# Sinkhorn attention: who takes the column peaks off the scores, and in how many exponentials

### What does this kernel compute?

```python
# 128 sequences of 128 tokens, 64 features, 4 heads of 16
scores = einsum('bhid,bhjd->bhij', q, k) * SCALE
sT = swapaxes(scores, -2, -1)
rotated = 0.5 * ((cos + sin) * scores + (cos - sin) * sT)
quantum = rotated + 0.1 * einsum('bhid,bhjd->bhij', q, q) * ent
mixed = (1.0 - g) * scores + g * quantum
la = mixed / tau
for _ in range(5):
    la = la - logsumexp(la, axis=-1, keepdims=True)
    la = la - logsumexp(la, axis=-2, keepdims=True)
la = la - 0.5 * (logsumexp(la, axis=-1, keepdims=True) + logsumexp(la, axis=-2, keepdims=True))
attn = exp(la)
out = einsum('bhij,bhjd->bhid', attn, v)
```

### What does the change do?

In the j,i orientation the column peaks are no longer the exponential's bias. TensorE adds them beforehand, right after they are known, by two matmuls of an identity against the peaks broadcast over 128 columns each (256 columns in a matmul, one matmul for each PSUM bank). The j,i half of a unit, four sequences, then goes through one exponential over 512 elements in place of four over 128. The i,j orientation is as it was. bcast(t, n) gives an access of [P, m, n] that repeats each element n times.

```diff
@@ ScalarE, exp(k, parity, n) @@
-                        for ji, (t, peaks) in enumerate(((k_ij, rmax), (k_ji, cmax))):
-                            for i in range(2):
-                                for m in range(2):
-                                    ins = e.activation(t[parity][:, h, 4 * half + 2 * i + m, :],
-                                                       pair_rows(n, m, ji)[:, i * S:(i + 1) * S], ACT.Exp,
-                                                       bias=peaks[:, n % 2, m, i:i + 1],
-                                                       accum_out=row_sums[:, h, 4 * half + 2 * i + m:4 * half + 2 * i + m + 1] if ji == 0 else None)
+                        for i in range(2):
+                            for m in range(2):
+                                b = 4 * half + 2 * i + m
+                                e.activation(k_ij[parity][:, h, b, :], pair_rows(n, m, 0)[:, i * S:(i + 1) * S], ACT.Exp,
+                                             bias=rmax[:, n % 2, m, i:i + 1], accum_out=row_sums[:, h, b:b + 1])
+                        ins = e.activation(k_ji[parity][:, h, 4 * half:4 * half + 4, :].rearrange(
+                            "p (i m) t -> p m i t", m=2), both_rows(n, 1), ACT.Exp)
                         ins.then_inc(s.exped, 1)
@@ TensorE, shift(k, n, peaks, ready, along, done) @@
                         e.wait_ge(ready, G(k) * UNITS + n + 1)
+                        if along:
+                            for m in range(2):
+                                e.matmul(pair_rows(n, m, 1), one_ident[:], bcast(peaks[:, n % 2, m], S),
+                                         start=False, stop=True, skip_group_check=True)
                         for m in range(2):
                             for i in range(2):
                                 mm = e.matmul(pair_rows(n, m, 1 - along)[:, i * S:(i + 1) * S],
```

### Where does the old version spend its time?

One profiled execution on the slowest core, in us unless ns is written; L12 is line 12 of the kernel. 1 busy time (PEld: TensorE's weight loads), 2 busy tenths in 40 slices (PEclk: granted clock), 3 DMA queues, 4 the chain that ended last, 5 costly groups with the idle time before them and its releaser, 6 DMA issues. The chain is left out here.

```text
span 3986.8 us, 139385 instructions
## 1 busy us (share of the span) xinstructions
PE 3487.8 (87%) x50593; PEld 2256.2 (57%) x50593; DVE 2539.2 (64%) x4872; ACT 2810.2 (70%) x6343; POOL 2183.7 (55%) x3042
## 2 busy tenths in 40 slices
PE   5888989898889888988899989488888888599999
PEld 3555555555555555555555555267777777344443
DVE  5877777777777777777777777345555554422222
ACT  2788878888888788878888888356666664266665
POOL 3666666666666666666666664225555544333333
PEclk7999999999999999999999999599999999699999
DMA  3322222232222322222233222000000000133332
GB/s 96 92 83 83 85 86 85 85 87 82 82 83 86 87 83 82 86 82 85 85 87 87 85 84 60 1 3 3 3 3 3 3 3 3 38 69 74 68 75 61
DMA packets 247584, 250.56 MB, mean 63 GB/s; under 512 B 42320, under 2 KB 242384, under 8 KB 242896
## 3 DMA queue, kind: packets, MB, share of 16 engines
q1 hardware_dynamic: 247120, 244.29, 22.2%
HBM read 138.81 MB, written 105.38 MB: 61 GB/s over the span
## 5 line engine op out<-in xcount | busy, mean ns | idle before, releaser
L404 DVE TENSOR_REDUCE mx<-scores 128x8 bf16<-128x1024 f32 x768 | 937.9, 1221 | 524.0 <-PE scores L698 516.0
L574 ACT ACTIVATE prob<-scores 128x512 f32<-128x512 f32 x768 | 457.8, 596 | 234.8 <-PE scores L716 222.9
L577 ACT ACTIVATE prob<-biased 128x512 f32<-128x512 f32 x768 | 485.0, 631 | 187.9 <-DVE biased L414 186.4
L528 POOL TENSOR_TENSOR rstd<-var,minus_half 128x4 f32<-128x4 f32 x384 | 394.8, 1028 | 291.7 <-DVE var L481 291.5
L414 DVE TENSOR_TENSOR biased<-scores,bias 128x512 f32<-128x512 f32 x768 | 522.2, 680 | 0.0
L733 PE MATMUL attended<-prob,v 128*32 128x128 f32 x12288 | 497.0, 280 | 13.6 <-issue 12.8
L710 PE MATMUL scores<-neg_ident,mx 128*128 128x128 bf16 x6144 | 479.8, 221 | 1.4 <-DVE mx L404 1.4
L698 PE MATMUL scores<-right,left 32*128 32x128 f16 x6144 | 305.4, 217 | 191.1 <-ACT prob L574 138.2
L1664 ACT ACTIVATE m_hid<-m_bank,m_b 128x512 f32<-128x512 f32 x512 | 324.0, 683 | 204.5 <-PE m_bank L1625 204.5
L716 PE MATMUL scores<-bias,ident 128*128 128x512 f16 x1536 | 461.2, 382 | 0.0
L733 PEld LDWEIGHTS attended<-prob,v 128*32 128x32 f32 x12288 | 290.4, 109 | 191.1 <-issue 110.9
(11 more groups left out here) (267 smaller groups left out, 7021.4 us busy)
## 6 DMA issues: line engine op xcount, KB each, us to landing
q_image<-qt SPq DMA_DIRECT2D x768, 128.0 KB
left<-q_image SPq DMA_DIRECT2D x384, 128.0 KB, 2.1
right<-q_image SPq DMA_DIRECT2D x384, 128.0 KB, 2.3
m_gate_rows<-gates_dram SPq DMA_DIRECT2D x64, 512.0 KB, 6.2
out<-x_sb SPq DMA_DIRECT2D x8, 512.0 KB, 3.8
moe_w_sb<-moe_w SPq DMA_DIRECT2D x1, 1024.0 KB, 6.5
hid<-mlp SPq DMA_DIRECT2D x1, 768.0 KB, 4.8
bias<-c_bias SPq DMA_DIRECT2D x2, 256.0 KB, 3.1
```

The lines of the kernel that those rows point to most:

```text
L404: e.tensor_reduce(mx[:, 2 * (pair % 2):2 * (pair % 2) + 2, :], pairs_ps[:, pair % 2].rearrange("p h (b t) -> p h b t", t=S), AX.X, ALU.max ...
L528: e.tensor_tensor(rstd[:], var[:], c.minus_half[:, 0:GB], ALU.pow).then_inc(rooted, 1)
L574: e.activation(prob[:, 2 * pair + 1, :], score_ps[(2 * pair + 1) % SBANKS][:], ACT.Exp, scale=SCALE).then_inc(s.exped, 1)
L577: e.activation(prob[:, 2 * pair, :], biased[:, pair % 2, :], ACT.Exp, scale=SCALE).then_inc(s.exped, 1)
```

### What were the times without the change?

| | |
|---|---|
| time, median of 3 | 3987.13 us (3985.83 to 3989.28) |
| the profiled execution's own time, and its span | 3988.61 us, 3986.8 us |
| the Sinkhorn stage in the span | about 2550 to 3420 us |
| a full round, from one round's first scores (2901.49) to the next one's (2952.54) | 51.05 us |
| busy in one round's 51 us window: TensorE, VectorE, ScalarE, GpSimd | 44.58, 30.15, 31.46, 25.92 us |
| exponentials i,j in that window | 32, 364 ns each, and 32 reads of the accumulator, 201 ns |
| exponentials j,i in that window | 32, 389 ns each |
| TensorE's granted clock in that window | 1.00 |

### What did the forecast say?

The slot's last engine was taken to set the pace: VectorE in six slots, the copied sums in two, TensorE in about two. Sixteen rounds lose 2.4 us, the filling round returns 1.5, leaving 1 us: 3987 us, range 3974 to 4000.

### Faster or slower?

The edit hardly moved the run time (-0.26%).

| | before | after |
|---|---|---|
| time, median (lowest to highest) | 3987.13 us (3983.6 to 3989.28, 9 runs) | 3977.66 us (3970.3 to 3979.46, 9 runs) |
| ratio | 1 | 0.9974, 95% interval 0.9964 to 0.9984 |
| span of the profiled execution | 3986.8 us | 3977.0 us |

The kernel became faster by 0.26%. The time lies in the forecast range. But the forecast's likeliest case, with 0.54, was a change within 0.2%, and it gave 0.22 to a kernel that is faster by more than that.

What follows compares the result with a forecast made beforehand.

Steps and rivals of the forecast that it cites:

- the forecast range: Time of the whole kernel: 3974 to 4000 us, around a predicted 3987 us.
- the forecast's likeliest case: Whole kernel: time within 0.2% of before, chance 0.54, against 0.22 for faster and 0.24 for slower.
- the two added matmuls: In front of TensorE in a slot: two of 256 columns estimated at 0.25 us, from 0.32 us for four of 128.
- the single exponential: On ScalarE in a slot: 0.54 us over 512 elements against 0.99 us for four, some 0.45 us less.
- The net from the first matmul of the shift to the copied sums: ScalarE's chain in a slot: gains only 0.2 us net, as the matmuls stand before the exponentials.
- TensorE's own queue: About two slots of a round where neither wait shows: TensorE sets the pace, each loses 0.25 us.
- VectorE's row peaks arrive last: Six slots of a round, weight loads waiting 4.9 us: added work is swallowed and the gain not seen.
- two slots wait for the copied sums: Two slots of a round, weight loads waiting 1.8 us: these gain about 0.15 and 0.2 us.
- A usual round: Sum of one round's slots: 0.5 - 0.35 = 0.15 us lost.
- sixteen rounds were counted as usual ones: Rounds with exponentials beside a scaling pass: 0.15 us lost in each of 16, 2.4 us in all.
- the copied sums gate most slots: Strongest case for faster: net 0.2 us comes back in 8 x 16 slots, 26 us, time 3961 us; no separate chance.
- The filling round: The one round before the sixteen, ScalarE setting the pace in most units: gives back about 1.5 us.

### Why was the prediction near in time and missed the gain?

**The main cause.** The kernel became faster (3987.13 to 3977.66 us, ratio 0.9974) because ScalarE's shorter work counts in the rounds in which the pipeline fills. With the change in the first four of the sixteen sets alone the kernel took 3977.39 us against 3985.29 before, with the change in the last twelve alone 3986.12. A round does the scaling passes of one set, in slots t = 1 to 10, and makes the K matrices (the exponentials) of the next set, in eight units; the first round, called -1, only makes K. In the traces the first four rounds, -1 to 2, gave back 1.50, 2.16, 1.25 and 0.24 us, 5.15 in all, and a usual round went from 51.06 to 51.11 us. What the medians differ by beyond that is open (see below).

**The prices in a slot.** The prediction put the two added matmuls at 0.25 us, and they moved TensorE on by 0.23. It put the single exponential at 0.54 us from its start to the next instruction, in place of 0.99 for the four, and it was 0.53. The net from the first matmul of the shift to the copied sums was to be 0.2 us, and was 2.81 - 2.57 = 0.24. At full clock these held.

**Which engine sets the pace in a usual round.** The prediction said that in about two slots TensorE's own queue does, each losing 0.25 us: slots t = 5 and t = 8 went from 4.69 to 4.91 and from 4.61 to 4.83 us. It said that where VectorE's row peaks arrive last nothing changes: t = 6 and t = 7 went by -0.07 and +0.07. It said that two slots wait for the copied sums and gain 0.15 and 0.2: t = 9 gained 0.03 and t = 10 gained 0.35, so the split between them was wrong and the sum, 0.38 against 0.35, near. A usual round was to lose 0.15 us, and lost 0.05.

**The step that failed: sixteen rounds were counted as usual ones.** The prediction read the waits in the window from 2897 to 2948 us, where all side work of the neighbouring sets is running, and multiplied by 16. Only fifteen rounds have exponentials beside scaling passes, as the first of the sixteen sets is made in round -1 and the last round makes none; that alone is worth 0.15 us of its sum. The larger part is that rounds 0 to 2 are not usual ones: the side work is partly absent there. In the kernel before VectorE was busy for 19.05 us of round 0 and GpSimd for 5.36, against 30.21 and 25.98 in round 3 (windows from one round's start to the next; busy us of TensorE, its weight loads, VectorE, ScalarE and GpSimd):

```profile
2596.88:2644.83 47.95, 40.95 (x862) 32.17 (x862) 19.05 (x41) 26.52 (x114) 5.36 (x4) 0.97 0.01 3
2743.23:2794.28 51.05, 44.64 (x967) 36.93 (x967) 30.21 (x79) 31.46 (x124) 25.98 (x19) 1.00 0.01 3
```

So in rounds 0 and 1 most slots wait for the copied sums. The waits of the weight loads in 2600 to 2690 us (total, times, longest) show it, in the kernel before:

```profile
PEld a_bank L1500 <- ACT a_rows L1157: 11.4, 16, 1.4
PEld a_units L1393 <- DVE a_rmax L1219: 0.9, 2, 0.7
```

and in the kernel after:

```profile
PEld a_bank L1504 <- ACT a_rows L1157: 5.5, 14, 0.7
```

Before, TensorE waited for the copied sums 16 times in 90 us, against twice in 51 us of a usual round. Slots that took 4.54 us take 4.25. Rounds 0 to 2 gave 3.65 us by this, where 3 x 0.15 us of loss had been forecast. In rounds 0 and 1 the case holds that the prediction named as the strongest against it, that the copied sums gate most slots; in the usual rounds it does not.

**The filling round: the sum met, not its parts.** Round -1 was looked at by itself, with 1.5 us forecast and 1.50 measured. But at a granted clock of 0.50 a unit went from 5.24 to 5.12 us only, since the two matmuls cost more there (4.70 us without them, so 0.42); one unit at full clock went from 4.11 to 3.79. The seven distances from the first unit to the eighth gave 0.84 us together, and the stretch from the eighth to the round's end 0.66 (8.24 to 7.58 us), in which TensorE's granted clock was 0.50 before and 0.69 after. With the change in the first four sets alone the same round took 43.07 us. So that the figure came out to the hundredth is luck in part.

**Where ScalarE's saving comes from.** The prediction priced one exponential of 512 elements in place of four of 128 as a whole, and did not price the bias by itself. With the two matmuls but four exponentials whose bias was a column of zeros, the kernel took 4002.52 us, against 3984.53 before: that is TensorE's share, a loss of 18 us. With the same four exponentials without bias it took 3983.6 us against 3985.29 before, so with the two matmuls in place dropping the bias alone gave back some 20 us: 389 ns of one exponential became 302, and four moved ScalarE on by 0.63 us and not 0.99. The merging into one brought the rest, 0.63 to 0.53 us. A usual round takes 51.06 us before, 51.96 with TensorE's part alone, 51.27 without the bias, 51.11 with one exponential. So most of what ScalarE saves comes from the bias.

The Trainium skill, page "ScalarE: Activation LUTs", section "What ACT_TABLE_LOAD costs", states for an ACTIVATE with immediate scale and bias 186 ns + 0.833 ns for each element, and about 93 ns more for each operand that points at a column. The trace agrees: 698 against 607 ns at 512 elements and 389 against 302 ns at 128, so 91 and 87 ns, and 607 and 302 ns against the 613 and 293 that the page's formula gives as an estimate.

**Where the rest of ScalarE's saving went.** Without the two matmuls, and so with the column peaks left out of the j,i orientation, the kernel took 3966.28 us against 3985.29. That is 19 us, from eight units in each of 16 sets that each free ScalarE for 0.99 - 0.53 = 0.46 us, 59 us in all. Much of the remainder lies in slots where VectorE or TensorE is last: t = 5 and t = 8 kept their 4.69 and 4.61 us there. The added matmuls then take more than half of the 19 us back: with them it is 3977.66 us.

**What stays open.** The rounds account for 5.15 - 0.64 = 4.5 us of the 9.5 between the medians. Of the pair of traces, 3.1 us more lie ahead of the Sinkhorn stage and 0.6 behind it, in code that is the same, and 1.6 us in one slot at a lowered clock before. Over all eight traces of this study the stage's first copy (a_zset) started between 2542.9 and 2551.0 us, with no order by the change, so such a lead looks like scatter of an execution. But the interval of the ratio, 6.4 to 14 us, does not reach down to 4.5. One candidate is the clock in round -1. At 1.2 GHz (granted clock 0.5) a unit there takes 5.24 us before and 5.12 after, and at 2.4 GHz 4.11 and 3.79. With the change in the first four sets alone two such quick units, and 2.51 us in place of 3.44 from the first unit to the second, at a granted clock of 0.90 and not 0.50, made that round 43.07 us. These are four of its units, with the starts of the first matmuls of their scores:

```profile
2566.65 1.22 PE L1388 MATMUL a_units<-a_mt,a_ut 32*128 32x128 f32 x8 [1.62 <-ACT a_k_ji L1155]
2571.77 0.71 PE L1388 MATMUL a_units<-a_mt,a_ut 32*128 32x128 f32 x8
2575.56 0.71 PE L1388 MATMUL a_units<-a_mt,a_ut 32*128 32x128 f32 x8 [1.41 <-ACT a_k_ji L1155]
2579.36 1.22 PE L1388 MATMUL a_units<-a_mt,a_ut 32*128 32x128 f32 x8 [1.42 <-ACT a_k_ji L1155]
```

Whether the added matmuls make TensorE's full clock more frequent there isn't settled: of the other traces with them in round -1, one had two quick units, two had one and one had none; of the three without them, one had one and two had none. The mean granted clock over whole executions points the same way. It was 0.9731 over 27 executions of the kernel before and 0.9751 over the nine of the kernel after, of which the quickest (3970.3 us) had 0.978 and the slowest (3979.46 us) 0.974. The three other kernels that have the matmuls in the first four sets and no zeros as the bias of four exponentials had 0.9745 to 0.9751; the two without the matmuls there had 0.9732 and 0.9736. The one with four exponentials and a bias of zeros has the matmuls too, and had 0.9735. This goes with the time; that it is the cause of the other 5 us, and where in the execution the clock is gained, is not shown.

### What carries over to other kernels?

In a software pipeline, read the waits in the filling rounds too, not only in a usual one times the number of rounds: here ScalarE set the pace in most of the first three of seventeen rounds, and they held 4.9 us of gain against 0.05 us of loss in a usual one. Work moved from one engine to another is priced by the slots in which each is last; the saving on ScalarE was 59 us, and without the two matmuls in its place it was worth 19. And before merging instructions, see what each operand costs: here the column's bias cost four exponentials 0.36 us of ScalarE (0.99 to 0.63), and their merging into one saved 0.10 more.

### What did the runs show of the hardware that was not expected?

An exponential of 128 columns took 389 ns with a bias from a column and 302 ns without, the column being the peaks or zeros alike; at 512 columns, with zeros, 698 ns and without 607. Two bf16 matmuls of 256 columns, with a moving operand that repeats each of two elements 128 times, moved TensorE on by 0.23 us at a granted clock of 1.00. At 0.5 they made a unit of the filling round 5.12 us against 4.70 without them, so 0.42 us. In the kernel before and in the one without the two matmuls, one slot of a usual round took 6.22 us and not 4.61. In the kernel before, TensorE had been at a granted clock of 1.00 and busy for 4.47 of 5 us, fell to 0.78 and 0.88 in the next two windows of 5 us, and was at 1.00 again. With the change in the last twelve sets alone a slot of round 0 took 5.59 us and not 4.55 in the same way: 1.00 and busy for 4.64 of 5 us, then 0.77 and 0.89. What lowered it, no run shows.
